# Value copies of local attention split between ScalarE and VectorE, and query projections of relative attention one slot sooner

### Which function is being tuned?

```python
# local attention, six layers, DIM_HEAD = 64, HEADS = 16, WINDOW = 32
q, k, v = split(shift_tokens(x) @ Wqkv)              # per head, 64 wide
q = rotary(l2norm(q) * qs);  k = rotary(l2norm(k) * ksc)
sim = einsum('bhwie,bhwje->bhwij', bq, look(bk)) * 8.0   # own window and the one before
attn = softmax(where(mask, -max, sim), -1)
out = einsum('bhwij,bhwje->bhwie', attn, look(bv))
x = out @ Wo + x

# attention with relative positions, 16 heads of 8
AC = einsum('bhld,bhmd->bhlm', q + u_bias, k)
BD = einsum('bhld,hrd->bhlr', q + v_bias, r)
score = (AC + _rel_shift(BD)) / sqrt(8)
out = einsum('bhlm,bhmd->bhld', softmax(score, -1), v)
return out @ Wo + bo
```

### What does the change do?

In the narrow case ScalarE copies the values that lie on the lower 64 partitions of PSUM (two copies in place of four), and VectorE copies those of the upper 64 (two copies) at the end of its step, with a semaphore of its own that the readers and the next writers of the bank wait for as well. In relative attention the query projections of each batch are placed one slot sooner (the pipeline begins one slot sooner for it), and VectorE takes the maximum of a unit ahead of the additions of the query biases in a slot that has both.

```diff
             if s > OL and (s - OL) % 2 == 0:
                 pe.wait_ge(sem("v"), min(s, N))
+                if narrow:
+                    pe.wait_ge(sem("v_upper"), min(s, N))
...
                 if s >= 1:
                     pe.wait_ge(sem("v"), s)
+                    if narrow:
+                        pe.wait_ge(sem("v_upper"), s)
...
             sp_.wait_ge(sem("v"), u + 1)
+            if narrow:
+                sp_.wait_ge(sem("v_upper"), u + 1)
...
+    def value_part(u, c, e):
+        return (va[DH * e:DH * e + DH, u % RING, :].rearrange("p (c j d) -> p c j d", c=2, j=4)[:, c, :, 0:DH],
+                psum[DH * c:DH * c + DH, V, :].rearrange("p (j e d) -> p e j d", j=4, e=2)[:, e, :, :])
...
-            for c in range(2):
-                for e in range(2):
-                    last = act.activation(
-                        va[DH * e:DH * e + DH, r, :].rearrange("p (c j d) -> p c j d", c=2, j=4)[:, c, :, 0:DH],
-                        psum[DH * c:DH * c + DH, V, :].rearrange("p (j e d) -> p e j d", j=4, e=2)[:, e, :, :],
-                        ACT.Copy)
+            for e in range(2):
+                last = act.activation(*value_part(u, 0, e), ACT.Copy)
             last.then_inc(sem("v"), 1)
...
+        def keep_upper(u):
+            dve.wait_ge(sem("v_in"), u + 1)
+            if u >= RING:
+                dve.wait_ge(sem("weighed"), u - RING + 2)
+            for e in range(2):
+                last = dve.tensor_copy(*value_part(u, 1, e))
+            last.then_inc(sem("v_upper"), 1)
...
                 rotate(s, 1, 1)
                 norms(s, 1)
+                if narrow:
+                    keep_upper(s)
...
-    FIRST = -AHEAD - 2
+    FIRST = -AHEAD - 3
...
-        side[b * PER - AHEAD - 2] += [("q", b, 0)]
-        side[b * PER - AHEAD - 1] += [("q", b, 1)]
+        side[b * PER - AHEAD - 3] += [("q", b, 0)]
+        side[b * PER - AHEAD - 2] += [("q", b, 1)]
...
+                if 0 <= n < N:
+                    top(n)
                 for kind, b, j in side[n]:
                     if kind == "q":
                         query(b, j)
-                if 0 <= n < N:
-                    top(n)
```

### Where does the old version spend its time?

One profiled execution on the slowest core, in us unless ns is written; L12 is line 12 of the kernel. 1 busy time (PEld: TensorE's weight loads), 2 busy tenths in 40 slices (PEclk: granted clock), 3 DMA queues, 4 the chain that ended last, 5 costly groups with the idle time before them and its releaser, 6 DMA issues. The chain is left out here.

```text
span 3879.3 us, 101870 instructions
## 1 busy us (share of the span) xinstructions
PE 3391.8 (87%) x41304; PEld 1972.9 (51%) x41304; DVE 2241.7 (58%) x3852; ACT 1757.8 (45%) x3405; POOL 1561.9 (40%) x2608
## 2 busy tenths in 40 slices
PE   6999779888997898899799879879987988999798
PEld 3444556545453565466366546536654654454444
DVE  4333547475444775676477567647746764566533
ACT  2222325344244664465366456546645652455322
POOL 0000427164000873577187267628726750233200
PEclk7999879999798999999899999989998998899899
DMA  1110001010000111111111111111101100777322
GB/s 50 63 51 34 2 25 25 17 28 19 8 1 32 34 32 39 29 32 30 38 33 33 35 33 32 27 40 33 32 32 35 33 24 24 253 240 248 129 76 70
DMA packets 114598, 198.91 MB, mean 51 GB/s; under 512 B 20080, under 2 KB 77744, under 8 KB 110896
## 3 DMA queue, kind: packets, MB, share of 16 engines
q1 hardware_dynamic: 111184, 190.53, 16.4%
q10 hardware_dynamic: 2928, 1.61, 0.1%
HBM read 89.44 MB, written 51.51 MB: 36 GB/s over the span
## 5 line engine op out<-in xcount | busy, mean ns | idle before, releaser
L1280 PE MATMUL psum<-s_wqkv,s_hT 128*128 128x512 f32 x1344 | 711.9, 618 | 101.9 <-DVE s_hT L1573 89.9
L1526 POOL TENSOR_TENSOR s_cs<-s_cs,s_sn 128x512 f32<-128x512 f32 x448 | 568.2, 1270 | 269.5 <-DVE s_sn L1601 269.5
L1554 POOL TENSOR_TENSOR s_qn<-s_cs,s_rn 128x512 f32<-128x512 f32 x448 | 457.5, 1043 | 0.6
L1596 DVE TENSOR_TENSOR s_cs<-psum,s_tab 128x512 f32<-128x512 f32 x448 | 308.4, 688 | 214.5 <-ACT s_sq L1442 178.3
L1442 ACT ACTIVATE s_sq<-psum 128x512 f32<-128x512 f32 x448 | 266.8, 596 | 109.1 <-PE psum L1280 107.0
L1455 ACT ACTIVATE s_qT<-psum 128x512 f32<-128x512 f32 x224 | 133.8, 597 | 389.1 <-PE psum L1287 389.1
L1601 DVE TENSOR_TENSOR s_sn<-psum,s_tab 128x512 f32<-128x512 f32 x448 | 305.0, 681 | 0.0
L1606 DVE TENSOR_REDUCE s_ss<-s_sq 128x8 f32<-128x512 f32 x448 | 302.8, 676 | 0.0
L1280 PEld LDWEIGHTS psum<-s_wqkv,s_hT 128*128 128x128 f32 x1344 | 213.9, 198 | 170.9 <-DVE s_hT L1573 96.9
L1477 ACT ACTIVATE s_va<-psum 64x256 f32<-64x256 f32 x768 | 288.5, 376 | 19.6 <-PE psum L1280 12.9
L273 POOL MEMSET s_ones<- 128x128 f32 x13 | 2.7, 204 | 720.8 <-POOLq L84 720.8
(11 more groups left out here) (379 smaller groups left out, 6978.2 us busy)
## 6 DMA issues: line engine op xcount, KB each, us to landing
rel_d<-s_raw SPq DMA_DIRECT2D x64, 768.0 KB, 4.0
s_vb<-s_va SPq DMA_DIRECT2D x576, 65.0 KB, 2.0
s_rel<-rel_d SPq DMA_DIRECT2D x64, 512.0 KB, 5.5
s_cb<-comb_d SPq DMA_DIRECT2D x18, 1024.0 KB, 6.7
s_wqkv<-in_l_wqkv SPq DMA_DIRECT2D x7, 1536.0 KB, 6.3
s_vb<-s_va SPq DMA_DIRECT2D x48, 130.0 KB, 2.2
s_vb<-s_va SPq DMA_DIRECT2D x192, 32.5 KB, 1.8
s_wo<-in_l_wo SPq DMA_DIRECT2D x7, 512.0 KB, 6.8
```

Source lines behind the costliest of these rows:

```text
L1280: pe.matmul(psum[:, bank, :], hT[:, b % 2, cols(t, P)], wqkv[:, cols(kind * G + g, BANK)], start=True, stop=True).then_inc(sem(name), 1)
L1526: pool.tensor_tensor(cs[:, kind, u % 3, :], cs[:, kind, u % 3, :], sn[:, kind, u % 2, :], ALU.add).then_inc(sem(name), 1)
L1554: pool.tensor_tensor(qn[:, kind, u % 2, :].rearrange("p (h d) -> p h d", h=8), cs[:, kind, u % 3, :].rearrange("p (h d) -> p h d", h=8), o ...
L1596: dve.tensor_tensor(cs[:, kind, u % 3, :].rearrange("p (h d) -> p h d", h=8), x, over(tab[:, t, 2 * kind, :], [0, 8], [1, DH]), ALU.mult)
```

### What were the times without the change?

| | |
|---|---|
| time, median of 3 | 3867.92 us (3866.3 to 3875.76) |
| profiled execution, own time | 3881.13 us |
| its span | 3879.3 us |
| TensorE matmul busy | 3391.8 us (87%) |
| VectorE busy | 2241.7 us (58%) |
| ScalarE busy | 1757.8 us (45%) |
| GpSimd busy | 1561.9 us (40%) |
| narrow value copies, ScalarE, 768 | 288.5 us, mean 376 ns |
| granted TensorE clock, mean | 0.939 |

### What happened to the run time?

Run time went up by 1.2%.

The changed kernel takes 3915.96 us (median of 4, 3915.21 to 3922.79) against 3867.11 us before (median of 4 here, one run more than in the table ahead): 48.9 us more, ratio 1.0115, 95% interval 1.0096 to 1.0134. The profiled execution of after took 3922.79 us, its span is 3921.0 us.

The account below looks back on a forecast made before the run. The prediction took VectorE's normalisation to hold up TensorE's weighing in narrow-window steps without an output projection. About +48 us there and -10 us in relative attention gave about +38 us: 3905 us, range 3872 to 3932.

Parts of the forecast that it names:

- ScalarE's exponential was not the last to come: Narrow-window steps without output projection: VectorE's normalisation ends at 2011.67 us, after the exponential at 2011.52, and TensorE waits for VectorE.
- The prediction's way to a faster kernel: Narrow-window attention: VectorE's copies fit its idle time, weighing starts 0.3 us sooner 94 times; 3830 us; faster given 0.12.
- In steps with an output projection the delay vanishes: Narrow-window attention: VectorE's 1.31 us of idle time behind the normalisation absorbs the delay in these steps.
- The term of the copies: Narrow-window steps without output projection: VectorE's two copies, about 0.68 us, delay the weighing about 0.5 us, 94 times, about +48 us.
- The term of relative attention: Relative attention: a slot of lead removes 7.2 us of waits, the earlier maximum releases GpSimd sooner, a shared slot costs; -10 us.
- The local term: Narrow-window attention: later weighing in steps without an output projection, 94 times 0.5 us, about +48 us.

### Why was the prediction right?

**The main cause.** VectorE's two new copies stand on the loop that sets the time of every second step of local attention. In a step without an output projection, TensorE can start weighing the values only when VectorE has normalised the outputs of the unit before, and VectorE works in order: sums of squares, reciprocal, maximum, centring, normalisation. The copies were put behind the sums, so everything after the sums came later, and TensorE's wait for the normalisation grew from 0.72 to 1.44 us in one such step, and from 78 to 143 us in all. The split of the value copies alone, with relative attention as before, took 3937.7 us against 3870.8 us (ratio 1.0169). With VectorE's copies of every second unit, those on this loop, moved to a place in the next step where VectorE waits for ScalarE anyway, the kernel took 3880.6 us (ratio 1.0019). VectorE does the same work in both; the place is what costs.

**"ScalarE's exponential was not the last to come": right, and it was the step that everything hung on.** The weighing waits for ScalarE's exponential and for VectorE's normalisation. The two ended only 0.15 us apart before, at 2011.52 and 2011.67 us, and the profile puts 152.3 us of idle weight loading down to the exponential and 78.0 us of idle matmul time to the normalisation:

```profile
PEld psum L1341 <- ACT s_prT L1448: 152.3, 100, 1.8
```

Whoever reads only this line would expect half of ScalarE's copies to give 0.6 us a step. With half of ScalarE's copies left out and given to nobody, the kernel took 3867.9 us against 3870.8 us: 3 us by the medians, 6 us by the ratio (0.9985), though the exponential ended 0.8 us ahead of the normalisation. The prediction's way to a faster kernel, an earlier exponential worth 0.3 us in each of these steps, had left this out: even if VectorE's copies had fitted into idle time, the weighing would still have waited for the normalisation.

**"In steps with an output projection the delay vanishes": right.** VectorE had 1.31 us of idle time there and has 0.47 us now. By the medians this kind of step even fell from 8.41 to 8.29 us, as it did with ScalarE's copies merely left out; the step without a projection grew from 7.35 to 8.13 us. So ScalarE's relief was worth 0.12 us a pair in a place that the prediction didn't look at, and hid a little of the loss.

**The term of the copies was too small.** The prediction took 0.68 us for two copies, from an add of half the width behind which the next operation started after 0.34 us, took off 0.17 us of idle time and came to 0.5 us in 94 steps, +48 us. (94 is the count of a window that ends short of the stage; there are 96 such steps.) The copies put 1.02 us between the sums and the reciprocal (0.59 us before, 1.61 us after). The maximum gained back 0.25 us, since it now follows the reciprocal after 0.12 us where it had followed after 0.37 us, so it comes 0.77 us later, and a step of this kind is 0.78 us longer. A pair of steps grew by 0.67 us in the median, 96 times: +64 us from the two traces, +65 us with the split alone. The step that failed is that the copies would overlap their neighbours as the full-width operations do. Neighbours on the same partitions overlap: the sums start 0.60 us behind an operation that takes 0.68. The copies do not: two of 0.427 us take 0.87 us, and the first starts 0.71 us behind the start of the sums. With the halves swapped between the engines, so that the first copy reads and writes from partition 0 like its neighbours, it starts 0.60 us behind the sums, and the split alone took ratio 1.0129 in place of 1.0169 (the two intervals overlap; the median pair of steps was 0.15 us shorter). The Trainium skill, "VectorE: DVE Perf Modes", section "Two Vector instructions with no wait between them", has a model in which an instruction is held until all earlier ones have finished if its input or output begins in another group of 32 partitions than the last input from, or output into, the same memory did. By that model all three transitions around the copies are held in the changed kernel; the traces agree, with 0.71 against 0.60 us for the first of them.

**The term of relative attention was too small too.** The prediction gave -10 us, from 7.2 us that the relative products waited for the query additions and something for the earlier maximum. The relative half alone (query projections one slot sooner, the maximum ahead of the additions) took 3851.0 us against 3870.8 us (ratio 0.9955), -17 us. From the first to the last reciprocal of the stage the two kernels with this half of the change took 290.8 us each; the five without it, 302.9 to 305.6 us. That is 12 us or more, so the waits of one consumer were not the measure: VectorE's idle time ahead of the query additions fell from 31.1 us to 13.6 us, and the maximum no longer stands behind it. The head of the stage, from the first query addition to the first reciprocal, took 48 and 50 us with this half and 54 to 60 us in the five traces without it, at a granted clock of 0.96 and 0.90 against 0.74 to 0.87. Part of that may be chance: without this half too the head took 60 us at 0.74 and 54 us at 0.87. That the schedule is what brings the higher clock there wasn't tried, nor how the gain divides between the slot and the order of the maximum.

**The errors went against each other.** +65 and -17 us came out where +48 and -10 had been said: +48 by the parts, +48.9 us measured, +38 forecast, inside the range. The local term was 17 us off and the whole only 11 us, and that much is luck; direction and mechanism are not.

### What carries over to other kernels?

Before work is moved from a busy engine to an idler one, look at which of the waits ends last at the consumer, and by how much. An engine at 58% of the span was the wrong one to load at that place, and the engine relieved was 0.15 us short of mattering. Then look for a gap of the receiving engine in the order of its own work, if need be in the next step: here the split cost 65 us with all copies at the end of their step, and 7 us with every second unit's copies in the next. A task that is in no hurry (a projection two slots ahead) should stand behind the one that releases other engines: here that order and an earlier slot together gave 17 us, not tried apart.

### What did the runs show of the hardware?

- VectorE's copy of 64 partitions by 256 elements from PSUM took 427 ns, an add of 128 by 256 took 420 ns. The two are different operations, but half the partitions brought no less time: dividing this work by partitions took whole instructions from one engine and gave them to the other.
- In these traces full-width operations of VectorE that begin on the same partitions and have nothing to wait for start 0.08 us before the end of the one ahead (0.60 us behind the start of one of 0.68 us). Behind a change from partition 0 to 64 or back, the next starts only 0.02 to 0.03 us after the end: 0.11 us each time. With the two halves swapped between the engines, the way from the sums to the reciprocal was 0.15 us shorter, 14 us in 96 steps; the first copy's earlier start explains 0.11 us of it, and the two copies together are shorter too, 0.84 us against 0.87 us. Why that is stays open.
